# Expert stages written straight, a gate bias moved to VectorE, a shorter last sum and lighter stage ends in a two-layer graph network

### What does this kernel compute?

```python
xn = _layernorm(x)
x = x + _L0_gnn_ref(xn, src, dst, ...) + _L0_mix_ref(xn[None], ...)[0]
# 16 experts, hidden width 512, relu; logits = z @ gate_w + gate_b, softmax over the top 2
x = x + _L0_ffn_ref(_layernorm(x)[None], ...)[0]
xn = _layernorm(x)
x = x + _L1_gnn_ref(xn, src, dst, ...) + _L1_mix_ref(xn[None], ...)[0]   # three max pools over the edges
# 8 experts, hidden width 256, gelu; softmax over all, weights of the top 2 scaled to sum 1
#   out = tokens + sum over e of combine[:, e] * (gelu(tokens @ w1[e] + b1[e]) @ w2[e] + b2[e])
x = x + _L1_ffn_ref(_layernorm(x)[None], ...)[0]
```

### Which lines change?

- The expert stages: GpSimd and VectorE no longer loop over turns of eight places; their streams are written out for all places. GpSimd reads the indices where the routing wrote them, without the copy at the head of each turn, gathers only for places that exist, and no longer sends eight small dummy writes at the start. SyncE, TensorE and ScalarE keep their loops, with the last turn written apart so that nothing is loaded or flipped for places past the end.
- The sum at the end: the normalised rows of the second layer stay in SBUF (`layer.rows`) and VectorE adds them to `x` in between, during the expert stage. The last stage then loads only the two expert outputs, all groups at once, from two queues, and adds them into `x`.
- The gate bias of the first layer is added by VectorE in one addition over all logits instead of by one matmul per tile, and TensorE runs 32 extra matmuls at the start of that stage.
- Stage ends: ten blocks close with `no_gpsimd_drain=True`, and the barrier behind the clearing of semaphores is by semaphores only.

```diff
@@ Core.retire
             self.nc.clear_and_free_semaphores(self.live)
-            self.nc.all_engine_barrier()
+            self.nc.all_engine_barrier(sem_only=True)
@@ setup, edge_walk, convolve0, route, experts, finish_layer0, update, finish_layer1
-        block = own.enter_context(nc.Block())
+        block = own.enter_context(nc.Block(no_gpsimd_drain=True))
@@ Scores
     def score(self, pe, t):
...
-        if more:
-            last = pe.matmul(out, self.c.ones[0:1, :], self.gate_bias[:, :], start=False, stop=True)
         last.then_inc(self.gated, 1)
+    def take_with_bias(self, vec, logits, bias):
+        vec.wait_ge(self.gated, NT)
+        vec.tensor_tensor(logits[:, :, :], self.by_tile(),
+                          bias[:, :].unsqueeze(1).to_broadcast([P, NT, self.X]), ALU.add)
+WARM = 32
@@ convolve0, tensor
+            for n in range(WARM):
+                pe.matmul(c.bank[7][:, :], c.ident[:, 0:P // 2].bitcast(BF16), c.keep[:, 0:256].bitcast(BF16),
+                          start=True, stop=True)
             pe.wait_ge(w_in, 2 * 16)
@@ route, vector
-            step(vec.memset(tile_f[:, :], 0.0))
...
-            for at in range(T, T + B, STREAMS):
-                step(vec.tensor_copy(r.tile_expert[:, at:at + STREAMS], r.tile_expert[:, T - STREAMS:T]))
-            vec.memset(r.read_idx[:, T:], 0)
-            vec.memset(r.write_idx[:, T:], 2 * NP)
@@ experts, gpsimd
-            for q in range(B):
-                pool.dma_start(first_sent[0:1, q:q + 1], c.eps[0:1, 0:1]).then_inc(sent[q], 16)
-            pool.tensor_copy(idx[:, 0, :], r.read_idx[:, 0:B]).then_inc(staged, 1)
-            pool.wait_ge(staged, 1)
-            for q in range(B):
-                gather(q)
-            with pool.Fori(0, turns) as i:
-                for q in range(B):
-                    pool.wait_ge(arrived[q], i * 16 + 16)
-                    pool.wait_ge(sent[q], i * 16 + 16)
-                pool.sem_inc(go, 1)
-                pool.tensor_copy(idx[:, 0, :], r.read_idx[:, bass.ds(i * B + B, B)])
-                pool.tensor_copy(idx[:, 1, :], r.write_idx[:, bass.ds(i * B, B)]).then_inc(staged, 1)
-                pool.wait_ge(staged, i + 2)
-                for q in range(B):
-                    pool.wait_ge(flipped, i * B + (q + 1))
-                    pool.sem_inc(go, 1)
-                    gather(q)
-                    pool.wait_ge(result_ready, i * B + (q + 3))
-                    pool.sem_inc(go, 1)
-                    pool.indirect_dma_start(out[:, :], bass.IndirectOffsetOnAxis(idx[:, 1, q:q + 1], 0),
-                                            result[:, q, :], None).then_inc(sent[q], 16)
+            for n in range(B):
+                gather(n)
+            for n in range(T):
+                if n + B < T:
+                    pool.wait_ge(flipped, n + 1)
+                    gather(n + B)
+                pool.wait_ge(result_ready, n + 3)
+                pool.indirect_dma_start(out[:, :], bass.IndirectOffsetOnAxis(r.write_idx[:, n:n + 1], 0),
+                                        result[:, n % B, :], None).then_inc(sent[n % B], 16)
@@ experts, vector (in place of the loop)
+            for n in range(T):
+                b, stream = n % 2, n % STREAMS
...
+                if addend is not None and n % 2 == 1 and n // 2 < NT:
+                    vec.tensor_tensor(c.x[:, n // 2, :], c.x[:, n // 2, :], addend[:, n // 2, :], ALU.add)
+                if n >= B:
+                    vec.wait_ge(sent[n % B], n // B * 16)
...
@@ finish_layer1
-            with sp.Fori(0, G) as g:
-                es.sync(sp, g)
-            with sp.Fori(0, G) as g:
-                sp.wait_ge(done, g + 1)
-                sp.dma_start(group_rows(out, g), es.total[:, bass.ds(g * J, J), :]).then_inc(saved, 16)
+            for g in range(G):
+                load(sp, 0, g)        # ScalarE's queue loads half 1
+            for g in range(G):
+                sp.wait_ge(summed, g * J + J)
+                sp.dma_start(group_rows(out, g), c.x[:, rows_of(g), :]).then_inc(saved, 16)
```

More of the change, by code:

```diff
@@ L1405, with __init__ @@
 class Scores:
-    def __init__(self, c, name, sb, z, gate, experts, gate_bias=None):
-        self.c, self.z, self.gate, self.gate_bias, self.X = c, z, gate, gate_bias, experts
+    def __init__(self, c, name, sb, z, gate, experts):
+        self.c, self.z, self.gate, self.X = c, z, gate, experts
         self.cols = sb("z_cols", [P, 2, KD, P])
@@ L1432, in score, with by_tile @@
         out = self.out[:, t * self.X:t * self.X + self.X]
-        more = self.gate_bias is not None
         for k in range(KD):
             last = pe.matmul(out, self.cols[:, t % 2, k, :], self.gate[:, k, :], start=(k == 0),
-                             stop=(k == KD - 1 and not more))
-        if more:
-            last = pe.matmul(out, self.c.ones[0:1, :], self.gate_bias[:, :], start=False, stop=True)
+                             stop=(k == KD - 1))
         last.then_inc(self.gated, 1)
+    def by_tile(self):
+        return self.out[:, 0:NT * self.X].rearrange("p (t e) -> p t e", t=NT)
     def take(self, act, logits):
         act.wait_ge(self.gated, NT)
-        act.copy(logits[:, :, :], self.out[:, 0:NT * self.X].rearrange("p (t e) -> p t e", t=NT))
+        act.copy(logits[:, :, :], self.by_tile())
+    def take_with_bias(self, vec, logits, bias):
[3 more added lines that the diff above has]
+WARM = 32
 def convolve0(c, logits):
@@ L1453, in convolve0 @@
         gate = sb("gate", [P, KD, 16])
-        gate_bias = sb("gate_bias", [1, 16])
+        gate_bias = sb("gate_bias", [P, 16])
         z = sb("z", [P, NT, D])
-        scores = Scores(c, "conv0", sb, z, gate, 16, gate_bias)
+        scores = Scores(c, "conv0", sb, z, gate, 16)
         norm = RowNorm(c, sb, "conv0")
@@ L1498, in _ @@
                     scores.copy(act, t)
-            scores.take(act, logits)
         @block.vector
         def _(vec):
+            vec.wait_ge(w_in, 2 * 16)
             for g in range(G):
@@ L1512, in _ @@
             norm.scales_of(vec, G - 1)
+            scores.take_with_bias(vec, logits, gate_bias)
 B = 8
@@ L1531, in __init__ @@
         self.weight = sb("weight", [P, 2, NT])
-        self.read_idx = sb("read_idx", [P, places + B], U32)
-        self.write_idx = sb("write_idx", [P, places + B], U32)
-        self.tile_expert = sb("tile_expert", [P, places + B], I32)
+        self.read_idx = sb("read_idx", [P, places], U32)
+        self.write_idx = sb("write_idx", [P, places], U32)
+        self.tile_expert = sb("tile_expert", [P, places], I32)
 def route(c, r, name, all_softmax):
@@ L1574, in route @@
         v = [sb(f"v{i}", [P, T]) for i in range(4)]
-        at_least = sb("at_least", [P, T + B, X])
-        tile_f = sb("tile_f", [P, T + B])
+        at_least = sb("at_least", [P, T, X])
+        tile_f = sb("tile_f", [P, T])
         step_sem, made, exp_go, exp_done, picked, ranked, hot, listed, high_ready, worth_ready = c.sems(
@@ L1579, in route @@
             "worth_ready")
-        block = own.enter_context(c.nc.Block())
+        block = own.enter_context(c.nc.Block(no_gpsimd_drain=True))
         ranks = c.bank[0][:, 0:X * NT]
@@ L1737, in _, with experts @@
             last.then_inc(listed, 1)
-def experts(c, r, name, table, w1, b1, w2, b2, act_func):
+def experts(c, r, name, table, w1, b1, w2, b2, act_func, addend=None):
     X, T = r.experts, r.tiles
@@ L1772, in experts @@
         down_b_in = c.sems(name, *(f"down_b_in{s}" for s in range(STREAMS)))
-        staged, go, flipped, cols_ready, up, hidden_ready, down, result_ready = c.sems(
-            name, "staged", "go", "flipped", "cols_ready", "up", "hidden_ready", "down", "result_ready")
+        flipped, cols_ready, up, hidden_ready, down, result_ready = c.sems(
+            name, "flipped", "cols_ready", "up", "hidden_ready", "down", "result_ready")
         passed = c.sem(f"{name}_passed")
-        block = own.enter_context(c.nc.Block())
+        block = own.enter_context(c.nc.Block(no_gpsimd_drain=True))
         out = c.dram["expert_out"]
         turns = T // B
+        assert addend is None or NT <= T // 2
         table_w1 = w1.rearrange("e (k p) f -> e p k f", p=P)
@@ L1787, in _, with gather @@
         def _(pool):
-            def gather(q):
+            def gather(n):
+                q = n % B
                 pool.indirect_dma_start(rows[:, q, :], None, table[:, :],
-                                        bass.IndirectOffsetOnAxis(idx[:, 0, q:q + 1], 0)).then_inc(arrived[q], 16)
-            for q in range(B):
-                pool.dma_start(first_sent[0:1, q:q + 1], c.eps[0:1, 0:1]).then_inc(sent[q], 16)
-            pool.tensor_copy(idx[:, 0, :], r.read_idx[:, 0:B]).then_inc(staged, 1)
-            pool.wait_ge(staged, 1)
-            for q in range(B):
-                gather(q)
-            with pool.Fori(0, turns) as i:
-                for q in range(B):
-                    pool.wait_ge(arrived[q], i * 16 + 16)
```

(140 more changed lines are left out.)

12 lines of the change are left out of this document (5 added, 7 removed).

### What does the profiler show before the change?

How to read it: one execution, slowest core, us unless ns; L and a number is a source line. 1 busy time by engine, 2 the same in 40 slices (tenths; PEclk the granted TensorE clock), 3 DMA queues, 4 the chain that set the end, 5 groups by cost and what they waited for, 6 DMA issues and landing times. The chain is left out here.

```text
span 3159.9 us, 38733 instructions
## 1 busy us (share of the span) xinstructions
PE 2171.6 (69%) x9645; PEld 1651.1 (52%) x9645; DVE 1691.2 (54%) x3811; ACT 506.6 (16%) x1358; POOL 1937.2 (61%) x2041
## 2 busy tenths in 40 slices
PE   5547776367994645366658899995598988854770
PEld 4224554256993422133336777774477777633760
DVE  4556666452124445455544666664766666656223
ACT  3002121132333511000102000000200000023220
POOL 1777777614552077777766777775477777730661
PEclk8766887658997777655558999998799999975895
DMA  6666666416436266666655666665366666621436
GB/s 206 221 225 221 212 221 204 157 63 182 149 108 188 85 232 225 210 218 206 223 178 178 210 210 219 214 211 177 118 215 211 218 213 210 214 84 40 141 117 192
DMA packets 231309, 578.67 MB, mean 183 GB/s; under 512 B 53288, under 2 KB 122696, under 8 KB 231240
## 3 DMA queue, kind: packets, MB, share of 16 engines
q0 software_dynamic: 94784, 257.55, 27.9%
q1 hardware_dynamic: 136456, 320.33, 27.7%
HBM read 313.57 MB, written 264.15 MB: 183 GB/s over the span
## 5 line engine op out<-in xcount | busy, mean ns | idle before, releaser
L758 DVE SCALAR_TENSOR_TENSOR walk_state<-walk_state,walk_mark,walk_ring 128x256 f32<-128x256 f32 x1600 | 774.3, 484 | 678.5 <-DMA walk_ring<-a,walk_idx 281.0
L726 POOL DMA_INDIRECT walk_ring<-a,walk_idx x768 | 747.3, 973 | 235.5 <-issue 159.4
L653 PE MATMUL bank<-graph_rows,walk_pick_hot 128*128 128x256 f32 x3200 | 734.9, 391 | 8.3 <-DVE walk_pick_hot L640 7.6
L653 PEld LDWEIGHTS bank<-graph_rows,walk_pick_hot 128*128 128x128 f32 x3200 | 622.2, 196 | 117.4 <-issue 18.3
L726 POOL DMA_INDIRECT walk_ring<-h,walk_idx x416 | 405.8, 976 | 249.2 <-DVE walk_state L772 122.8
L726 POOL DMA_INDIRECT walk_ring<-support,walk_idx x416 | 405.6, 975 | 188.0 <-issue 93.3
L640 DVE TENSOR_TENSOR walk_pick_hot<-bank,walk_node 128x3200 f32<-128x3200 f32 x64 | 222.9, 3483 | 1.4 <-PE bank L646 1.4
L1871 PE MATMUL bank<-experts_cols,experts_up_w 128*128 128x128 f32 x1496 | 196.3, 283 | 18.6 <-SPq L1836 10.2
L1929 DVE TENSOR_TENSOR experts_result<-bank,experts_down_b 128x256 f32<-128x256 f32 x120 | 50.9, 424 | 290.4 <-PE bank L1888 290.4
L1871 PEld LDWEIGHTS bank<-experts_cols,experts_up_w 128*128 128x128 f32 x1496 | 184.7, 199 | 21.3 <-issue 16.6
L1888 PE MATMUL bank<-experts_down_w,experts_hidden 128*128 128x256 f32 x736 | 182.8, 386 | 0.0
(11 more groups left out here) (413 smaller groups left out, 2802.9 us busy)
## 6 DMA issues: line engine op xcount, KB each, us to landing
state<-walk_state SPq DMA_DIRECT2D x128, 896.0 KB
state<-walk_state SPq DMA_DIRECT2D x128, 768.0 KB
walk_mix_cols<-z_cols SPq DMA_DIRECT2D x20, 640.0 KB, 6.3
walk_ring<-a,walk_idx POOLq DMA_INDIRECT x768, 2.8
experts_up_w<-in_L_ffn_w SPq DMA_DIRECT2D x18, 512.0 KB, 8.3
experts_down_w<-in_L_ffn_w SPq DMA_DIRECT2D x18, 512.0 KB, 5.4
walk_ring<-support,walk_idx POOLq DMA_INDIRECT x416, 3.1
walk_ring<-h,walk_idx POOLq DMA_INDIRECT x416, 2.9
```

What stands on the lines that cost most here:

```text
L653: last = pe.matmul(self.picked_bank(h), self.hot[:, h, t, :], self.rows[:, t, :], start=(t == 0), stop=(t == NT - 1))
L726: pool.indirect_dma_start(ring[:, j, :], None, table[:, :], bass.IndirectOffsetOnAxis(idx[:, h, j:j + 1], 0)).then_inc(arrived[j], 16)
L758: vec.scalar_tensor_tensor(out=state[:, j, :], in0=state[:, (j - 1) % RING, :], scalar=mark[:, h, j:j + 1], in1=row, op0=join, op1=merge). ...
```

### What were the times without the change?

| | |
|---|---|
| time, median of 3 runs | 3156.24 us (3153.77 to 3162.51) |
| the profiled execution's own time | 3161.64 us |
| its span in the profile | 3159.9 us |
| mean granted TensorE clock | 0.793 |
| TensorE matmul busy | 2171.6 us (69%) |
| VectorE busy | 1691.2 us (54%) |
| GpSimd busy | 1937.2 us (61%) |
| ScalarE busy | 506.6 us (16%) |
| DMA traffic | 578.67 MB, mean 183 GB/s |

### What was expected?

The prediction took GpSimd's issue to bound the second expert stage and TensorE the first. Its terms, 33 + 4 + 10 + 20 + 6 = 73 us, took 3156 to about 3083 us, between 3055 and 3108.

### Faster or slower?

Change in run time: -3.0%.

The changed kernel takes 3062.6 us in the median of 4 runs (3058.78 to 3064.25), against 3158.56 us for the kernel before (3153.77 to 3162.51, 4 runs). The ratio is 0.9695, 95% interval 0.9677 to 0.9713, so 96 us are gone. The profiled execution took 3064.25 us with a span of 3062.5 us and a mean granted TensorE clock of 0.8. The engines did nearly the same work: TensorE was busy 2170.2 us, VectorE 1691.0, GpSimd 1904.4; the DMA moved 573.39 MB. Most of what went is waiting.

A forecast was written before the change was run, and what follows sets the result against it.

The forecast's parts named there:

- second expert stage, without its end: Second expert stage: GpSimd's issue bounds it; removing turn-head drains, gathers past the end and start dummy writes saves 33 us.
- first expert stage, without its end: First expert stage: TensorE bounds it at 30.3 us a turn, most of the drain already hidden; about 4 us saved.
- last stage: Last stage: a third of the bytes goes and loads start at once, but stores share the DMA engines; about 10 us.
- GpSimd's drain at the ends of walks and expert stages: Stage ends behind GpSimd's DMAs: 4 us for each of four walks, 2 us for each of two expert stages; 20 us.
- bias, routing and barriers: Gate bias, routing and barriers: together perhaps 6 us, since VectorE and GpSimd mostly set the pace there.
- The start of an expert stage: Second expert stage's start: dummy writes take 4.2 us, of which the weight loads hide about half.
- The rival: Expert stages: written-out streams issue 0.6 us slower per place, eating 72 us; chances 0.025 for the same, 0.015 for slower.

### Why was the prediction right in direction and range and 20 us short?

The forecast was 3083 us between 3055 and 3108; the kernel takes 3062.6 us. The main cause of the gain is that waits at fixed points went: the turn's head and the dummy writes on GpSimd in the expert stages (31.4 us with those stages written straight and nothing else changed) and GpSimd's drain, its wait at the close of a block (17.8 us with the drains alone left out). A last stage that loads less, and all at once, gives 22.8 us (what the changed kernel loses when the old last stage is put back), and a bias matmul that stood on TensorE's path 14.3 us (moved alone). The terms, as forecast and as measured:

| term | forecast | measured |
|---|---|---|
| second expert stage, without its end | 33 | 25 (27.0 with it) |
| first expert stage, without its end | 4 | 7 (10.7 with it) |
| last stage | 10 | 24.9 |
| GpSimd's drain at the ends of walks and expert stages | 20 | 17.8 with the drain alone taken out |
| bias, routing and barriers | 6 | 14 to 16 |

The sum is nearer than its terms: 8 us too much for the second expert stage stand against 15 too little for the last stage and 8 to 10 too little for the bias, and that they offset each other in part was luck.

**The second expert stage: right mechanism, a new wait.** The forecast said that GpSimd's issue bounds the stage at 2.57 us a place and that the turn's head and the gathers past the end, 32 us together, would go. From the first scatter to the last the places got only 18 us shorter (160.2 to 142.2 us). SyncE reads twelve expert numbers at each turn's head for 8.1 us and meanwhile neither issues a weight load nor tells TensorE that the weights can stay; with GpSimd's head gone, TensorE stood up to 5.62 us for a late load and five times about 3 us for that word, and GpSimd behind it. With the reads spread over the places the stage fell to 147.54 us, 38.5 less than before, its places to 131.5 us, 28.8 less and near the 32 of the forecast, and GpSimd kept its pace to the end. In the kernel before, the same edit changed nothing that is clear of noise (ratio 0.9996). The forecast had looked for the engine that bounds the stage and not for the one that would be next.

The Trainium skill, "DMA: Bandwidth & Descriptors", section "Latency and other measured facts", gives about 600 ns as the floor of a register load (`tensor_load`). The trace differs: the 84 loads of this stage took 0.261 to 0.507 us each, with a median of 0.266; only with the register work around them does one follow the other every 0.64 us.

**The start of an expert stage: mis-sized.** Half of the eight dummy writes' 4.2 us was taken to be hidden by the weight loads. From the stage's start to the first scatter it was 23.9 and 19.8 us before and 17.4 and 13.2 after, 6.5 us less in each stage: the writes, the index copy and its wait stood fully before the first gather, which came 5.2 us after the stage's start before and 0.7 after, and TensorE waited for rows. What gave the other 2 us was not settled. In the first stage this and the drain (3.3 us) are all; its places take the same time (236.5 and 235.9 us), nearly as forecast, since TensorE bounds them: it is busy for 233 of 236 us there after the change.

**The last stage: the step that failed most.** The forecast gave it 10 us: a third of the bytes of a 49.5 us stretch would go, less what the stores would take back by sharing the DMA engines, and issuing all groups at once was worth nothing of its own. The third came out: with two loads a group but still group by group the stage took 38.46 us against 55.99, 17.5 less, VectorE's additions of those rows included. The deduction did not: with all groups issued at once VectorE's operations run for 20.85 us without a break beside the stores, and the stage took 31.08 us. The DMA engines were not at a limit: group by group they moved 218 to 246 GB/s, with all groups issued at once 348, and with the same bytes as before issued at once the stage took 43.26 us. Going group by group with two loads costs 7.4 us for four further round trips, an estimate of 1.8 us each. The Trainium skill, "DMA: Bandwidth & Descriptors", section "Anatomy of one DMA — SWDGE (gpsimd) path", has a fixed part of about 2.0 us a DMA for GpSimd's path, mostly the confirmation of the last byte. These loads go by SyncE and ScalarE, so the 1.8 us lies near that figure without testing it.

**The stage ends: right in sum, not in kind.** Each walk was given 4 us and each expert stage 2. The drains are 1.2, 1.2, 6.6 and 6.6 us behind the walks and 3.3 and 2.0 behind the expert stages, 20.9 in sum, and without them alone the kernel was 17.8 us faster. They come after the wait for the last scatter's own semaphore, so they are not its landing. The drains of the convolution and the updates (9 to 12 us) ran beside longer work and gave nothing, as the forecast had it by leaving them out.

**The bias: wrong engine.** The forecast held that VectorE and GpSimd mostly set the pace of the convolution. TensorE did, busy for 9.96 of 10 us in its windows, and the bias matmul, on one row and 16 columns, took 0.54 of 1.82 us a tile, with two weight loads and two passes in the trace. Moving it alone shortened the stage by 13.7 us and the kernel by 14.3. The 32 extra matmuls play no part: without them the time is the same (3061.19 us).

**The rival did not come.** Written-out streams were named as the way to a loss, 0.6 us more for each place. GpSimd's issue gap stayed at 0.30 us.

### What carries over to other kernels?

Before counting the gain of a removed wait, ask which engine's burst of small work that wait had been covering; here SyncE's register reads cost nothing measurable before and 12.7 us after, and spreading them made the kernel faster than both (3049.88 us). A load that is issued only when the one before it has landed shows a low rate that is no limit of the DMA: compare with a stretch of the same trace that moves more. And a tiny matmul on the busiest engine is priced by its place in that engine's stream, not by its size.

### What did the runs show of the hardware?

- GpSimd's drain has a length that its stage does not suggest: 1.2 us behind walks with 416 gathers, 6.6 us behind walks with 384, and 2.0 us behind the second expert stage with its loop but 9.2 us with the straight stream. What sets it was not settled.
- The granted clock of TensorE was 1.00 from 620 to 625 us, where the extra matmuls end, and 0.50 from 630 to 663 us, behind 4.80 us without work, although the profile shows TensorE busy for 9.80 of 10 us there with the transposes and the 16-column products.
- Additions of 0.43 us on VectorE, 25 of them, fitted into the second expert stage without a trace in its time (159.08 us with them, 159.22 without).
